# The last two results of a chain of four residual layers: x2 waited for group by group, eviction and stores by phase

## The chip, the core and the metric

The kernel runs on one core of a Trainium2 chip. The time is that of the device in microseconds (us), as the median of several executions; a trace of one profiled execution stands beside it. The core's engines run side by side, each through its own instruction queue, and meet at semaphores: TensorE (PE) multiplies, VectorE (DVE), ScalarE (ACT) and GpSimd (POOL) work on elements, SyncE (SP) issues the DMAs.

## The reference

There are 32 samples of 128 channels by 2048 positions in float32. Four residual layers follow each other. The first, third and fourth multiply each sample with a matrix of its own, mixed from eight matrices by a softmax over a small network on the sample's condition vector. The second is a convolution of nine taps in four groups of channels.

```python
def mixed(x, ...):                     # layers 0, 2 and 3
    att = softmax(net(embedding))
    agg_w = einsum('bk,koi->boi', att, weight[..., 0])
    agg_b = att @ bias_k
    return einsum('boi,bih->boh', agg_w, x) + agg_b[:, :, None]

def conv(x, ...):                      # layer 1
    out = conv_general_dilated(x, weight, window_strides=(1,), padding=[(4, 4)], feature_group_count=4)
    return out + einsum('nd,od->no', c, c_weight)[:, :, None] + bias[None, :, None]

x = x + mixed(x, L0)
x = x + conv(x, L1)
x = x + mixed(x, L2)
x = x + mixed(x, L3)
```

## The kernel before

The positions of a sample are laid out in four phases of 512 (`PH`, `T`), its channels in four groups of 32 (`G`). The identity of each residual is added to its matrix, and the last two mixed layers are multiplied into one matrix per sample. So each sample n passes three products on TensorE: `layer0_steps` (gives x1), `conv_steps` (gives x2), `out_steps` (gives the result y). Each operand is split into a high and a low part, and every product has three matmuls: high by high, low by high, high by low.

A matmul takes 32 rows of the array and 512 columns, and four of them, on different rows, run side by side. The four are called lanes: lane p computes phase p of x1 and of y, and group p of the convolution. Of a sample a lane does 12 matmuls for x1, 36 for x2 and 12 for y. `in_turn` writes the lanes' matmuls into TensorE's one queue, one of each lane in turn; lane g starts `LAG * g` = 2g turns late. At the end every lane runs its matmuls for y of sample 29, x2 of sample 31, y of sample 30 and y of sample 31. Ahead of the last, lane g lets 5 - 2g turns go by (`LAST_WAIT`): 5, 3, 1 and none.

The accumulators lie in PSUM, in two tensors of four banks: `aux_ps` for x1 and y, `cv_ps` for x2, and for y of sample 31 as well. For x2, ScalarE writes the high part of each group (`x2_hi`) and VectorE, behind it, the low part (`x2_lo`), which also frees the bank. Samples alternate between two such buffers. Ahead of a y, lane 0 waits until all four groups of x2 have their low parts (`x2_lo_done`); the other lanes stand behind it in the queue. The y of samples 0 to 30 are evicted by ScalarE, phase by phase (`evacuate_y`); of sample 31 ScalarE takes phases 0 and 2, VectorE 1 and 3.

A y is evicted into halves of `y_all`, two phases each, of which there are four in a ring. SyncE stores a half in one DMA of 512 KB when ScalarE has written both its phases (`store`), and the y of sample 31 in four DMAs of 256 KB, phase by phase (`store_last`). Its last instruction waits until all stores have landed.

Of the kernel before, what the change touches and what calls it, by code (L numbers as in the profile page):

```python
# [8 lines left out]
ALU = mybir.AluOpType  # L9
# [4 lines left out]
B = 32  # L14
L = 2048
K = 8
PH = 4
# [17 lines left out]
DMA = 16  # L35
PAIR = 2
QUAD = 4
HALVES = 2
PER = PH // HALVES
YBUFS = 4  # L40
CONV_A = 18
LAG = 2
LAST_WAIT = 5

# [20 lines left out]
def cond_resid_kernel(nc, x, net, consts, mix, bias, conv, c_weight, w3, out):  # L67
    with ExitStack() as ctx:  # L68
# [18 lines left out]
        y_all = sb("y_all", [P, YBUFS, PER, T])  # L87
# [12 lines left out]
        e_all = sb("e_all", [P, B])  # L100
# [69 lines left out]
        cv_ps = banks("cv_ps", G)  # L170

        aux_ps = banks("aux_ps", G)
# [93 lines left out]
        @block.sync  # L266
        def _(sp):
            def load_half(n, h):
                sp.dma_start(x_sb[n % 2][:, PER * h:PER * (h + 1)],
                             x[n, :, PER * h:PER * (h + 1), :]).then_inc(x_first[h], DMA)  # L270

            def load(n):

                wait(sp, x_lo_done, HALVES * (n - 1))
                sp.dma_start(x_sb[n % 2][:], x[n]).then_inc(x_loaded[n % 2], DMA)

            def save(src, scratch, first, last, saved):

                sp.dma_start(scratch[first:last].rearrange("q p x -> p q x"),
                             src[:, PAIR * first:PAIR * last, :].rearrange("p (q n) m -> p q (n m)",  # L280
                                                                           n=PAIR)).then_inc(saved, DMA)

            def replicate(scratch, dst, loaded, pair, phases):

                for p in phases:
                    sp.dma_start(dst[rows(p), pair % 2].rearrange("c g n m -> c g (n m)"),
                                 scratch[pair].rearrange("(g c) x -> c g x", g=G)).then_inc(loaded[pair % 2], DMA)

            def replicate_a0(pair, phases):
                if pair < B // PAIR:  # L290
                    sp.wait_ge(a0_saved[min(pair, 1)], DMA)
                    wait(sp, a0_split, 2 * PAIR * (pair - 1))
                    replicate(a0_dram, a0_rep, a0_rep_loaded, pair, phases)

            def replicate_m(pair, phases):
                if pair < B // PAIR:
                    sp.wait_ge(m_saved[min(PAIR * pair // QUAD, 1)], DMA)
                    wait(sp, m_split, 2 * PAIR * (pair - 1))
                    replicate(m_dram, m_rep, m_rep_loaded, pair, phases)

            def store_last(p):
                k = HALVES * (B - 1) + p // PER
                if p % 2 == 0:
                    sp.wait_ge(y_out, PH * (B - 1) + p // 2 + 1)
                else:
                    sp.wait_ge(last_out, p // 2 + 1)
                sp.dma_start(out[B - 1, :, p, :], y_all[:, k % YBUFS, p % PER]).then_inc(stored[k % YBUFS], DMA)

            def store(n, h):
                k = HALVES * n + h  # L310
                sp.wait_ge(y_out, PH * n + PER * (h + 1))
                sp.dma_start(out[n, :, PER * h:PER * (h + 1), :], y_all[:, k % YBUFS]).then_inc(stored[k % YBUFS], DMA)


            sp.dma_start(net_sb[:, :N_W1], net[:, :N_W1]).then_inc(net_loaded, DMA)
            sp.dma_start(net_sb[:, N_W1:], net[:, N_W1:]).then_inc(net2_loaded, DMA)
            sp.dma_start(mix_f[0], mix[:, 0]).then_inc(mix_loaded[0], DMA)
            sp.dma_start(consts_sb[:], consts).then_inc(consts_loaded, DMA)
            sp.dma_start(cw_sb[:], c_weight).then_inc(c_weight_loaded, DMA)
            for n in range(1, NL):  # L320
                sp.dma_start(mix_f[n], mix[:, n]).then_inc(mix_loaded[n], DMA)
            sp.dma_start(bias_sb[:], bias.rearrange("k (n m) -> k n m", n=NL)).then_inc(bias_loaded, DMA)
            load_half(0, 0)
            load_half(0, 1)
            sp.dma_start(w3_sb, w3.rearrange("p (k m) -> p k m", k=K)).then_inc(e_loaded, DMA)
            sp.dma_start(conv_f[:], conv).then_inc(conv_loaded, DMA)
            sp.wait_ge(d_ready, 1)
            sp.dma_start(d_dram, d_sb[:]).then_inc(d_saved, DMA)

            sp.wait_ge(*mix_taken(NOG - 2))  # L330
            sp.wait_ge(*mix_taken(NOG - 1))
            save(a0_all, a0_dram, 0, 1, a0_saved[0])
            replicate_a0(0, range(PH))
            load(1)
            save(a0_all, a0_dram, 1, B // PAIR, a0_saved[1])
            load(2)
            sp.wait_ge(d_saved, DMA)
            for p in range(PH):
                sp.dma_start(d_all[rows(p)], d_dram.rearrange("(g c) b -> c g b", g=G)).then_inc(d_loaded, DMA)

            sp.wait_ge(mix_made, MIXES)
            replicate_a0(1, range(PH))
            sp.wait_ge(m_out, 1)
            save(m_all, m_dram, 0, QUAD // PAIR, m_saved[0])

            sp.wait_ge(e_made, 1)
            sp.wait_ge(bias_out, 1)
            replicate_m(0, range(PH))
            load(3)
            sp.wait_ge(m_out, B // QUAD)  # L350
            save(m_all, m_dram, QUAD // PAIR, B // PAIR, m_saved[1])
            for n in range(B):
                part = range(PER * (n % 2), PER * (n % 2 + 1))
                replicate_a0(n // 2 + 2, part)
                replicate_m(n // 2 + 1, part)
                if n + 4 < B:
                    load(n + 4)
                if 0 <= n - 1 < B - 1:
                    store(n - 1, 0)
                    store(n - 1, 1)  # L360
            for p in range(PH):
                store_last(p)
            for j in range(YBUFS):

                parts = HALVES * B // YBUFS + (j in [(HALVES * (B - 1) + h) % YBUFS for h in range(HALVES)])
                sp.wait_ge(stored[j], DMA * parts)

        @block.tensor
        def _(pe):
# [138 lines left out]
            def out_steps(n, p):  # L508

                if p == 0:  # L510
                    pe.wait_ge(m_split, 2 * (n + 1))
                    pe.wait_ge(x2_lo_done, PH * (n + 1))
                if n + 2 < B:
                    pe.wait_ge(x1_lo_done, PH * (n + 2) + p + 1)
                elif n + 2 == B:
                    pe.wait_ge(y_out, PH * (n - 1) + p + 1)
                i, steps = 0, 3 * G
                for g in range(G):
                    for w, a in ((m_hi, x2_hi), (m_lo, x2_hi), (m_hi, x2_lo)):
                        mm = pe.matmul(out_bank(n, p), w[n % 2][rows(p), g, :], a[n % 2][rows(p), g, :],  # L520
                                       start=(i == 0), stop=(i == steps - 1))
                        i += 1
                        if i == steps:
                            mm.then_inc(y_done, 1)
                        yield

            def lane(g):

                for _ in range(LAG * g):
                    yield  # L530
                for n in range(B - 1):
                    yield from layer0_steps(n + 1, g)
                    conv = conv_steps(n, g)
                    if 0 < n < B - 2:
                        yield from itertools.islice(conv, CONV_A)
                        yield from out_steps(n - 1, g)
                    yield from conv

                yield from out_steps(B - 3, g)
                yield from conv_steps(B - 1, g)  # L540
                yield from out_steps(B - 2, g)
                for _ in range(LAST_WAIT - LAG * g):
                    yield
                yield from out_steps(B - 1, g)

            def in_turn(quads, steps=None):
# [30 lines left out]
        def _(act):  # L577
# [71 lines left out]
                    evacuate_y(n - 1)  # L649
            evacuate_y(B - 3)  # L650
            x2_out(B - 1)
            evacuate_y(B - 2)

            evacuate_y(B - 1, range(0, PH, 2))

        @block.gpsimd
# [64 lines left out]
        def _(dve):  # L721
# [97 lines left out]
            for n in range(B + 1):  # L819
# [4 lines left out]
                if 2 < n + 2 < B:  # L824
                    split_x(n + 2, 0)
                    split_x(n + 2, 1)
            for p in range(1, PH, 2):
                k = HALVES * (B - 1) + p // PER
                dve.wait_ge(stored[k % YBUFS], DMA * (k // YBUFS))
                dve.wait_ge(y_done, PH * (B - 1) + p + 1)  # L830
                nc.vector.tensor_scalar(y_all[:, k % YBUFS, p % PER, :], cv_ps[:, p, :], e_all[:, B - 1:B], None,
                                        ALU.add).then_inc(last_out, 1)


_INS = ["x", "net", "consts", "mix", "bias", "conv", "c_weight", "w3"]
# [62 lines left out]
```

## Time and profile before

| | us |
|---|---|
| median of 3 runs | 485.5 (485.44 to 485.59) |
| the profiled execution itself | 486.75 |
| its span, first to last instruction | 484.9 |

| engine | busy us | share of the span |
|---|---|---|
| TensorE, matmuls | 478.2 | 99% |
| VectorE | 318.3 | 66% |
| ScalarE | 249.9 | 52% |
| GpSimd | 150.7 | 31% |

The profile counts from the first instruction. The share of an engine is a mean over the whole span, and the change concerns its last ten microseconds, from 473 us on; what bounds that end has to be read from timelines there. Matmuls are pipelined, so their starts say more than their lengths. In the names that the trace prints, buffer numbers and kinds are left out: `x_hi` and `x_lo` stand for the parts of x, x1 and x2 alike, `m_hi` and `m_lo` for the last matrix, and which is meant is told by the line: L498 the convolution, L520 y, L611 and L765 the high and low part of x2, L621 and L831 ScalarE's and VectorE's eviction of y, L312 and L307 stores by half and by phase, L366 the wait for all stores. The chain of waits follows the engines and does not show the stores at the very end; these stand in the timeline of SyncE and in the DMA share of windows.

### The profile page before, as it was taken

To read this page: it belongs to the slowest core of one execution; us is meant where nothing else is said; L and a number is where in the kernel's file an instruction comes from. 1 tells how busy PE (TensorE), PEld (TensorE's weight loads), DVE (VectorE), ACT (ScalarE), POOL (GpSimd) and SP (SyncE) were. 2 spreads that over 40 slices of the span, in tenths; PEclk is the share of its full clock that TensorE was granted. 3 is DMA by queue.
4 is the path that set the end of the run, shared out by engine and by line. 5 is a ranking of instruction groups with operands and counts; after the bars stand their busy time and mean duration, and the time that the engine had idled before them with its cause. 6 is when DMAs were issued, how large, how long until landed. Compare 5 with 4: busy or idle time off the path is not lost.

```text
span 484.9 us, 17710 instructions
## 1 busy us (share of the span) xinstructions
PE 478.2 (99%) x8003; PEld 456.3 (94%) x8003; DVE 318.3 (66%) x407; ACT 249.9 (52%) x416; POOL 150.7 (31%) x151
## 2 busy tenths in 40 slices
PE   8999999999999999999999999999999999999995
PEld 8988999999999999999999999999999999999994
DVE  2647678767676876767687776767787676767423
ACT  3673454555444545554455455544545554445444
POOL 2935143324233222414331331434223242430010
PEclk9999999999999999999999999999999999999999
DMA  8697966775547477664646677475657657451224
GB/s 280 221 328 242 274 203 194 218 220 198 176 125 222 154 220 218 203 211 112 215 149 212 212 215 218 132 210 135 219 187 218 219 172 220 112 201 48 84 88 174
DMA packets 38955, 92.86 MB, mean 191 GB/s; under 512 B 4568, under 2 KB 25440, under 8 KB 34912
## 3 DMA queue, kind: packets, MB, share of 16 engines
q1 hardware_dynamic: 38880, 91.73, 60.2%
q8 instruction: 63, 1.03, 0.9%
q14 instruction: 12, 0.10, 0.1%
HBM read 53.95 MB, written 37.77 MB: 189 GB/s over the span
## 4 chain that ended last, share of the span: by engine, by line
PE 98%; DMA 1%; DVEq 0%; issue 0%; DVE 0%
PE cv_ps L498 59%; PE aux_ps L478 18%; PE aux_ps L520 15%; PE cv_ps L434 2%; PE cv_ps L421 1%; PE aux_ps L421 1%; PE cv_ps L520 1%; DMA m_rep<-in_net_dram 1%; PE aux_ps L456 0%; PE cv_ps L400 0%; PE aux_ps L375 0%; DVEq L68 0%; PE cv_ps L375 0%; PE aux_ps L445 0%; PE aux_ps L390 0%; PE aux_ps L393 0%
## 5 line engine op out<-in xcount | busy, mean ns | idle before, releaser
L498 PE MATMUL cv_ps<-x_hi,conv_lo 32*128 32x512 f32 x1536 | 288.3, 391 | 0.0
L498 PE MATMUL cv_ps<-x_hi,conv_hi 32*128 32x512 f32 x1536 | 287.9, 390 | 0.0
L498 PE MATMUL cv_ps<-x_lo,conv_hi 32*128 32x512 f32 x1536 | 287.9, 391 | 0.0
L498 PEld LDWEIGHTS cv_ps<-x_lo,conv_hi 32*128 32x128 f32 x1536 | 175.1, 184 | 3.5
L498 PEld LDWEIGHTS cv_ps<-x_hi,conv_lo 32*128 32x128 f32 x1536 | 174.9, 184 | 3.3
L498 PEld LDWEIGHTS cv_ps<-x_hi,conv_hi 32*128 32x128 f32 x1536 | 174.1, 183 | 4.1
L765 DVE SCALAR_TENSOR_TENSOR x_lo<-cv_ps,d_all,x_hi 128x512 fp32r<-128x512 f32 x128 | 87.2, 744 | 135.2 <-ACT x_hi L611 135.2
L621 ACT ACTIVATE y_all<-aux_ps,e_all 128x512 f32<-128x512 f32 x124 | 75.0, 689 | 133.8 <-PE aux_ps L520 133.8
L611 ACT ACTIVATE x_hi<-cv_ps,d_all 128x512 fp32r<-128x512 f32 x128 | 77.5, 689 | 67.9 <-PE cv_ps L498 67.9
L478 PE MATMUL aux_ps<-x_hi,a_hi 32*128 32x512 f32 x512 | 99.7, 391 | 0.0
L478 PE MATMUL aux_ps<-x_hi,a_lo 32*128 32x512 f32 x512 | 99.4, 388 | 0.0
L478 PE MATMUL aux_ps<-x_lo,a_hi 32*128 32x512 f32 x512 | 99.3, 389 | 0.0
L520 PE MATMUL aux_ps<-x_hi,m_hi 32*128 32x512 f32 x496 | 96.2, 388 | 0.0
L520 PE MATMUL aux_ps<-x_hi,m_lo 32*128 32x512 f32 x496 | 95.7, 388 | 0.0
L520 PE MATMUL aux_ps<-x_lo,m_hi 32*128 32x512 f32 x496 | 95.0, 385 | 0.0
L739 DVE TENSOR_TENSOR x_lo<-x_sb,x_hi 128x1024 fp32r<-128x1024 f32 x62 | 84.8, 1368 | 6.7 <-ACT x_hi L597 4.6
L756 DVE SCALAR_TENSOR_TENSOR x_lo<-aux_ps,c_all,x_hi 128x512 fp32r<-128x512 f32 x128 | 87.2, 745 | 2.1 <-ACT x_hi L603 0.5
L603 ACT ACTIVATE x_hi<-aux_ps,c_all 128x512 fp32r<-128x512 f32 x128 | 77.5, 691 | 13.8 <-PE aux_ps L478 13.8
L682 POOL CAST a_hi<-a_rep 128x512 fp32r<-128x512 f32 x32 | 25.1, 783 | 181.9 <-DMA a_rep<-a_pairs 115.8
L478 PEld LDWEIGHTS aux_ps<-x_hi,a_hi 32*128 32x128 f32 x512 | 58.6, 183 | 2.0
L478 PEld LDWEIGHTS aux_ps<-x_lo,a_hi 32*128 32x128 f32 x512 | 58.5, 183 | 1.8
L478 PEld LDWEIGHTS aux_ps<-x_hi,a_lo 32*128 32x128 f32 x512 | 58.7, 184 | 1.4
(103 smaller groups left out, 474.0 us busy)
## 6 DMA issues: line engine op xcount, KB each, us to landing
x_sb<-in_x_dram SPq DMA_DIRECT2D x31, 1024.0 KB, 6.5
out_dram<-y_all SPq DMA_DIRECT2D x62, 512.0 KB, 7.2
a_rep<-a_pairs SPq DMA_DIRECT2D x64, 128.0 KB, 7.0
m_rep<-m_pairs SPq DMA_DIRECT2D x64, 128.0 KB, 6.0
a_pairs<-a_all SPq DMA_DIRECT2D x1, 1920.0 KB, 12.4
m_pairs<-m_all SPq DMA_DIRECT2D x1, 1792.0 KB, 11.3
m_all<-in_mix_dram SPq DMA_DIRECT2D x2, 512.0 KB, 5.4
x_sb<-in_x_dram SPq DMA_DIRECT2D x2, 512.0 KB, 7.3
```

Of the source, the lines that this page charges most:

```text
L421: mm = pe.matmul(mix_ps[t % MIX_RING][:, P * j:P * (j + 1)], mix_f[layer][rows(c), G * h + j, :], spread[rows(c), layer].rearrange("p b o ...
L434: mm = pe.matmul(prep_ps[m % RING][:, P * k:P * (k + 1)], a23_all[0][:, n, :], a23_all[1][:, n, :], start=True, stop=True)
L478: mm = pe.matmul(aux_ps[:, p, :], w[n % 2][rows(p), g, :], a[rows(p), g % PER, :], start=(i == 0), stop=(i == steps - 1))
L498: mm = pe.matmul(cv_ps[:, g, :], w[rows(g), j, :], a[n % 2][rows(g), q, s:s + T], start=(i == 0), stop=(i == steps - 1))
L520: mm = pe.matmul(out_bank(n, p), w[n % 2][rows(p), g, :], a[n % 2][rows(p), g, :], start=(i == 0), stop=(i == steps - 1))
L603: nc.scalar.activation(x1_hi[n % 2][:, p, 1:T + 1], aux_ps[:, p, :], ACT.Identity, bias=c0_all[:, n:n + 1]).then_inc(x1_hi_done, 1)
L611: nc.scalar.activation(x2_hi[n % 2][:, g, :], cv_ps[:, g, :], ACT.Identity, bias=d_all[:, g, n:n + 1]).then_inc(x2_hi_done, 1)
L621: nc.scalar.activation(y_all[:, k % YBUFS, p % PER, :], bank[:, p, :], ACT.Identity, bias=e_all[:, n:n + 1]).then_inc(y_out, 1)
L682: nc.gpsimd.tensor_copy(a0_hi[n % 2][:], src).then_inc(a0_split, 1)
L739: nc.vector.tensor_tensor(lo, x_sb[n % 2][:, PER * h:PER * (h + 1)], hi.bitcast(F32), ALU.subtract).then_inc(x_lo_done, 1)
L756: nc.vector.scalar_tensor_tensor(x1_lo[n % 2][:, p, 1:T + 1], aux_ps[:, p, :], c0_all[:, n:n + 1], x1_hi[n % 2][:, p, 1:T + 1].bitcast(F32 ...
L765: nc.vector.scalar_tensor_tensor(x2_lo[n % 2][:, g, :], cv_ps[:, g, :], d_all[:, g, n:n + 1], x2_hi[n % 2][:, g, :].bitcast(F32), ALU.add, ...
```

## The change

The empty turns ahead of the last y go. In that y, lane 0 waits for x2's low parts one group at a time, as it comes to them, and lane p waits once, for groups 0 to p, since its bank in `cv_ps` is the one that group p of x2 was read from. VectorE evicts phases 1 and 3 of sample 30's y as well, after the last low parts of x2, and SyncE stores that y in four DMAs by phase.

```diff
--- before.py
+++ after.py
@@ -40,7 +40,6 @@
 YBUFS = 4
 CONV_A = 18
 LAG = 2
-LAST_WAIT = 5
 
 
 
@@ -298,13 +297,15 @@
                     wait(sp, m_split, 2 * PAIR * (pair - 1))
                     replicate(m_dram, m_rep, m_rep_loaded, pair, phases)
 
-            def store_last(p):
-                k = HALVES * (B - 1) + p // PER
+            def store_phase(n, p):
+
+                k = HALVES * n + p // PER
+                done = 2 * (n - (B - 2)) + p // 2 + 1
                 if p % 2 == 0:
-                    sp.wait_ge(y_out, PH * (B - 1) + p // 2 + 1)
+                    sp.wait_ge(y_out, PH * (B - 2) + done)
                 else:
-                    sp.wait_ge(last_out, p // 2 + 1)
-                sp.dma_start(out[B - 1, :, p, :], y_all[:, k % YBUFS, p % PER]).then_inc(stored[k % YBUFS], DMA)
+                    sp.wait_ge(last_out, done)
+                sp.dma_start(out[n, :, p, :], y_all[:, k % YBUFS, p % PER]).then_inc(stored[k % YBUFS], DMA)
 
             def store(n, h):
                 k = HALVES * n + h
@@ -355,15 +356,15 @@
                 replicate_m(n // 2 + 1, part)
                 if n + 4 < B:
                     load(n + 4)
-                if 0 <= n - 1 < B - 1:
+                if 0 <= n - 1 < B - 2:
                     store(n - 1, 0)
                     store(n - 1, 1)
-            for p in range(PH):
-                store_last(p)
+            for n in range(B - 2, B):
+                for p in range(PH):
+                    store_phase(n, p)
             for j in range(YBUFS):
 
-                parts = HALVES * B // YBUFS + (j in [(HALVES * (B - 1) + h) % YBUFS for h in range(HALVES)])
-                sp.wait_ge(stored[j], DMA * parts)
+                sp.wait_ge(stored[j], DMA * (HALVES * B // YBUFS + 1))
 
         @block.tensor
         def _(pe):
@@ -509,13 +510,20 @@
 
                 if p == 0:
                     pe.wait_ge(m_split, 2 * (n + 1))
-                    pe.wait_ge(x2_lo_done, PH * (n + 1))
+                    if n < B - 1:
+                        pe.wait_ge(x2_lo_done, PH * (n + 1))
                 if n + 2 < B:
                     pe.wait_ge(x1_lo_done, PH * (n + 2) + p + 1)
                 elif n + 2 == B:
                     pe.wait_ge(y_out, PH * (n - 1) + p + 1)
                 i, steps = 0, 3 * G
                 for g in range(G):
+                    if n == B - 1:
+
+                        if p == 0:
+                            pe.wait_ge(x2_lo_done, PH * n + g + 1)
+                        elif g == 0:
+                            pe.wait_ge(x2_lo_done, PH * n + p + 1)
                     for w, a in ((m_hi, x2_hi), (m_lo, x2_hi), (m_hi, x2_lo)):
                         mm = pe.matmul(out_bank(n, p), w[n % 2][rows(p), g, :], a[n % 2][rows(p), g, :],
                                        start=(i == 0), stop=(i == steps - 1))
@@ -539,8 +547,6 @@
                 yield from out_steps(B - 3, g)
                 yield from conv_steps(B - 1, g)
                 yield from out_steps(B - 2, g)
-                for _ in range(LAST_WAIT - LAG * g):
-                    yield
                 yield from out_steps(B - 1, g)
 
             def in_turn(quads, steps=None):
@@ -649,8 +655,7 @@
                     evacuate_y(n - 1)
             evacuate_y(B - 3)
             x2_out(B - 1)
-            evacuate_y(B - 2)
-
+            evacuate_y(B - 2, range(0, PH, 2))
             evacuate_y(B - 1, range(0, PH, 2))
 
         @block.gpsimd
@@ -824,12 +829,14 @@
                 if 2 < n + 2 < B:
                     split_x(n + 2, 0)
                     split_x(n + 2, 1)
-            for p in range(1, PH, 2):
-                k = HALVES * (B - 1) + p // PER
-                dve.wait_ge(stored[k % YBUFS], DMA * (k // YBUFS))
-                dve.wait_ge(y_done, PH * (B - 1) + p + 1)
-                nc.vector.tensor_scalar(y_all[:, k % YBUFS, p % PER, :], cv_ps[:, p, :], e_all[:, B - 1:B], None,
-                                        ALU.add).then_inc(last_out, 1)
+            for n in range(B - 2, B):
+                bank = cv_ps if n == B - 1 else aux_ps
+                for p in range(1, PH, 2):
+                    k = HALVES * n + p // PER
+                    dve.wait_ge(stored[k % YBUFS], DMA * (k // YBUFS))
+                    dve.wait_ge(y_done, PH * n + p + 1)
+                    nc.vector.tensor_scalar(y_all[:, k % YBUFS, p % PER, :], bank[:, p, :], e_all[:, n:n + 1], None,
+                                            ALU.add).then_inc(last_out, 1)
 
 
 _INS = ["x", "net", "consts", "mix", "bias", "conv", "c_weight", "w3"]
```

On TensorE, where y of sample 31 begins (`x2_hi1`, `m_hi1` and `cv_ps` are sample 31's, `x2_hi0`, `m_hi0` and `aux_ps` sample 30's), before the change:

```order
L520 MATMUL aux_ps<-x2_hi0,m_hi0 128x512
L520 MATMUL aux_ps<-x2_hi0,m_lo0 128x512
L520 MATMUL cv_ps<-x2_hi1,m_hi1 128x512 [waits x2_lo_done,m_split]
L520 MATMUL cv_ps<-x2_hi1,m_hi1 128x512 x2
L520 MATMUL aux_ps<-x2_lo0,m_hi0 128x512
L520 MATMUL cv_ps<-x2_hi1,m_lo1 128x512 x3
L520 MATMUL cv_ps<-x2_hi1,m_hi1 128x512
L520 MATMUL cv_ps<-x2_lo1,m_hi1 128x512 x3
L520 MATMUL cv_ps<-x2_hi1,m_lo1 128x512
L520 MATMUL cv_ps<-x2_hi1,m_hi1 128x512 x3
```

and with it:

```order
L528 MATMUL aux_ps<-x2_hi0,m_lo0 128x512
L528 MATMUL aux_ps<-x2_lo0,m_hi0 128x512
L528 MATMUL cv_ps<-x2_hi1,m_hi1 128x512 [waits x2_lo_done,m_split]
L528 MATMUL aux_ps<-x2_hi0,m_lo0 128x512
L528 MATMUL aux_ps<-x2_lo0,m_hi0 128x512
L528 MATMUL aux_ps<-x2_hi0,m_hi0 128x512
L528 MATMUL cv_ps<-x2_hi1,m_lo1 128x512
L528 MATMUL aux_ps<-x2_lo0,m_hi0 128x512
L528 MATMUL aux_ps<-x2_hi0,m_hi0 128x512
L528 MATMUL aux_ps<-x2_hi0,m_lo0 128x512
L528 MATMUL cv_ps<-x2_lo1,m_hi1 128x512
L528 MATMUL cv_ps<-x2_hi1,m_hi1 128x512 [waits x2_lo_done]
```

The first matmul of sample 31 came with two more of its kind behind sample 30's last but one matmul; now it stands right behind the other lanes' running ones, and the two samples alternate.

On VectorE, the end of its queue, before:

```order
L756 SCALAR_TENSOR_TENSOR x1_lo1<-aux_ps,c0_all,x1_hi1 128x512 [waits x1_hi_done] x4
L765 SCALAR_TENSOR_TENSOR x2_lo0<-cv_ps,d_all,x2_hi0 128x512 [waits x2_hi_done] x4
L765 SCALAR_TENSOR_TENSOR x2_lo1<-cv_ps,d_all,x2_hi1 128x512 [waits x2_hi_done] x4
L831 TENSOR_SCALAR y_all<-cv_ps,e_all 128x512 [waits y_done,stored2]
L831 TENSOR_SCALAR y_all<-cv_ps,e_all 128x512 [waits y_done,stored3]
```

and with the change:

```order
L761 SCALAR_TENSOR_TENSOR x1_lo1<-aux_ps,c0_all,x1_hi1 128x512 [waits x1_hi_done] x4
L770 SCALAR_TENSOR_TENSOR x2_lo0<-cv_ps,d_all,x2_hi0 128x512 [waits x2_hi_done] x4
L770 SCALAR_TENSOR_TENSOR x2_lo1<-cv_ps,d_all,x2_hi1 128x512 [waits x2_hi_done] x4
L838 TENSOR_SCALAR y_all<-aux_ps,e_all 128x512 [waits y_done,stored0]
L838 TENSOR_SCALAR y_all<-aux_ps,e_all 128x512 [waits y_done,stored1]
L838 TENSOR_SCALAR y_all<-cv_ps,e_all 128x512 [waits y_done,stored2]
L838 TENSOR_SCALAR y_all<-cv_ps,e_all 128x512 [waits y_done,stored3]
```

Two evictions of sample 30 (`aux_ps`) stand between the last low parts of x2 and the two evictions of sample 31.

On SyncE, the end of its queue, before (the six stores of 128x1024 are those of samples 28, 29 and 30):

```order
L312 DMA out_dram<-y_all 128x1024 [waits y_out] x6
L307 DMA out_dram<-y_all 128x512 [waits y_out]
L307 DMA out_dram<-y_all 128x512 [waits last_out]
L307 DMA out_dram<-y_all 128x512 [waits y_out]
L307 DMA out_dram<-y_all 128x512 [waits last_out]
```

and with the change:

```order
L313 DMA out_dram<-y_all 128x1024 [waits y_out] x4
L308 DMA out_dram<-y_all 128x512 [waits y_out]
L308 DMA out_dram<-y_all 128x512 [waits last_out]
L308 DMA out_dram<-y_all 128x512 [waits y_out]
L308 DMA out_dram<-y_all 128x512 [waits last_out]
L308 DMA out_dram<-y_all 128x512 [waits y_out]
L308 DMA out_dram<-y_all 128x512 [waits last_out]
L308 DMA out_dram<-y_all 128x512 [waits y_out]
L308 DMA out_dram<-y_all 128x512 [waits last_out]
```

Sample 30's two stores have become four, which wait in turn for ScalarE (`y_out`) and VectorE (`last_out`), and stand ahead of those of sample 31.

## Rows read from the trace of the kernel before

**Rows 1.** The profile page: its head, busy time by engine, chain by engine.

```profile
span 484.9 us, 17710 instructions
PE 478.2 (99%) x8003; PEld 456.3 (94%) x8003; DVE 318.3 (66%) x407; ACT 249.9 (52%) x416; POOL 150.7 (31%) x151
PE 98%; DMA 1%; DVEq 0%; issue 0%; DVE 0%
```

**Rows 2.** Chain of waits from 473.8 us on: start us, us, what.

```profile
...
476.84 2.58 PE cv_ps L520 x39
...
479.48 0.20 DVE y_all L831
...
479.77 1.12 DVEq L68
```

**Rows 3.** Timeline of TensorE: start us, us, engine, line, operation, out<-in, shape.

```profile
472.55 0.39 PE L520 MATMUL aux_ps<-x_hi,m_hi 32*128 32x512 f32 x1
...
472.78 0.39 PE L520 MATMUL aux_ps<-x_hi,m_lo 32*128 32x512 f32 x1
...
475.75 0.39 PE L520 MATMUL aux_ps<-x_hi,m_hi 32*128 32x512 f32 x1
475.98 0.38 PE L520 MATMUL aux_ps<-x_hi,m_lo 32*128 32x512 f32 x1
476.33 0.50 PE L520 MATMUL cv_ps<-x_hi,m_hi 32*128 32x512 f32 x3
...
476.68 0.40 PE L520 MATMUL cv_ps<-x_hi,m_hi 32*128 32x512 f32 x1
...
478.95 0.41 PE L520 MATMUL cv_ps<-x_lo,m_hi 32*128 32x512 f32 x3
...
479.24 0.38 PE L520 MATMUL cv_ps<-x_lo,m_hi 32*128 32x512 f32 x1
```

**Rows 4.** Timelines of VectorE and ScalarE; in brackets the idle time before.

```profile
473.46 0.75 DVE L765 SCALAR_TENSOR_TENSOR x_lo<-cv_ps,d_all,x_hi 128x512 fp32r<-128x512 f32 x1 [8.39 <-ACT x_hi L611]
...
475.44 0.74 DVE L765 SCALAR_TENSOR_TENSOR x_lo<-cv_ps,d_all,x_hi 128x512 fp32r<-128x512 f32 x1
...
475.53 0.69 ACT L621 ACTIVATE y_all<-aux_ps,e_all 128x512 f32<-128x512 f32 x1 [0.37 <-PE aux_ps L520]
...
479.43 0.69 ACT L621 ACTIVATE y_all<-cv_ps,e_all 128x512 f32<-128x512 f32 x1 [1.48 <-PE cv_ps L520]
...
479.48 0.75 DVE L831 TENSOR_SCALAR y_all<-cv_ps,e_all 128x512 f32<-128x512 f32 x1 [3.29 <-PE cv_ps L520]
...
480.14 0.74 DVE L831 TENSOR_SCALAR y_all<-cv_ps,e_all 128x512 f32<-128x512 f32 x1
```

**Rows 5.** Timeline of SyncE's DMA issues, and its waits (total, times, longest).

```profile
477.98 0.33 SPq L312 DMA_DIRECT2D out_dram<-y_all  x1
...
480.14 0.33 SPq L307 DMA_DIRECT2D out_dram<-y_all  x1
...
480.52 0.43 SPq L307 DMA_DIRECT2D out_dram<-y_all  x1
...
481.50 0.46 SPq L307 DMA_DIRECT2D out_dram<-y_all  x1
...
SPq L366 <- DMA out_dram<-y_all: 2.5, 2, 1.4
```

**Rows 6.** Windows: length, busy by engine, granted clock, DMA share, GB/s.

```profile
477.75:479.75 2.00, 1.87 (x32) 1.40 (x25) 0.27 (x1) 0.52 (x2) 0.00 (x0) 1.00 1.03 422
480.75:481.00 0.25, 0.00 (x0) 0.00 (x0) 0.14 (x1) 0.00 (x0) 0.00 (x0) 1.00 0.10 41
481.00:483.50 2.50, 0.00 (x0) 0.00 (x0) 0.00 (x0) 0.00 (x0) 0.00 (x0) 1.00 1.05 393
482.25:482.50 0.25, 0.00 (x0) 0.00 (x0) 0.00 (x0) 0.00 (x0) 0.00 (x0) 1.00 1.10 336
483.50:483.75 0.25, 0.00 (x0) 0.00 (x0) 0.00 (x0) 0.00 (x0) 0.00 (x0) 1.00 0.62 221
```

## Prediction

> **What bounds the kernel now.** I read the page first. TensorE (PE) is busy 99% of the 484.9 us span, and 98% of the chain that ended last is TensorE [rows 1]. The change touches none of the work on TensorE up to the second last result, so only the last ten microseconds can move. There I read the chain of waits, then the timelines of TensorE, the two evicting engines and the store queue.
>
> The chain stays on TensorE until 479.42, and passes through VectorE's (DVE's) two evictions at the end [rows 2]. After that comes what this view leaves out: the stores. I use "turn" for one matmul in each of the four lanes, y30 and y31 for the last but one and the last result, and "phase" for a quarter of a result (128x512).
>
> TensorE: y30's first matmul starts at 472.55 and the lane's next at 472.78, so a turn is 0.23 us. At 475.75 and 475.98 only the last lane is left. Then comes the start of y31 at 476.33, 0.35 after the row before it, and its next turn at 476.68, again 0.35 later; y31's last matmuls start at 478.95 (three lanes) and 479.24 (the fourth) [rows 3]. So the three leading lanes, held back, finish together with each other and one turn before the last. All four phases of y31 therefore ask for eviction at once: ScalarE (ACT) and VectorE both begin 0.5 us behind, and VectorE's second one runs from 480.14 to 480.88 [rows 4].
>
> Stores: the four of y31 are issued from 480.14, 480.52, (one between) and 481.50 [rows 5]; SyncE spends 0.33 to 0.46 us on each, so the last is issued 0.62 after its data is there. The DMA engines begin on them at 480.97 (a share of 0.10 in the slice that ends at 481.00 is 0.025 us), and run full at 393 GB/s until 483.65 (0.62 of the slice from 483.50) [rows 6]. That is 2.68 us for four stores of 262,144 bytes, 0.67 each. SyncE's waits for them add 2.5 us to the end of the last issue, 481.96, which gives 484.46: 0.81 behind the last byte. The remaining 0.44 to 484.9 is the program's end. So the end is a train of four stores that starts when y31's FIRST phase is issued; the time of the last phase decides only if it comes more than 2 us behind the first.
>
> **The change part by part.**
>
> Lanes not held back. Five, three and one empty turns go; no matmul is added or removed. In the trace the first lane starts y30 at 472.55, needs 12 turns for it and 12 for y31, so its last matmul starts 23 x 0.23 later, at 477.84 instead of 478.95. The last lane's end is not tied to the hold-back: from its row at 475.98, eleven turns into its y30, thirteen turns of 0.23 lead to 478.97, against 479.24. The 0.27 is the two gaps of 0.35 at y31's start, 0.12 too long each. This term is outside the sum, because the store train covers it.
>
> Waits on x2 by group. One wait for all four groups becomes seven: four on lane 0, one on each other lane. VectorE writes x2's low parts from 473.46 to 476.18, one each 0.66 us [rows 4], so the groups are there at 474.21, 474.87, 475.53 and 476.18. Lane 0 asks at 475.31, 476.00, 476.69 and 477.38; the others' first matmuls come at 475.31 or later (group 1), at 475.75, where the trace shows the last lane alone (group 2), and two turns after 475.98, at 476.44 (group 3). The narrowest margin is 0.22. Behind a waiting matmul stand all the lanes' matmuls of TensorE's one queue, and behind these the evictions. The price of a satisfied wait: y30's own start has such waits and keeps 0.23 per turn [rows 3], which says 0; the start of y31, which really waited, lost 0.12 and 0.12. Bounds for seven waits: 0 to 1.68. I take 0, the nearest case, since all seven are satisfied when they are reached.
>
> Evictions. ScalarE's four for y30 become two, at no change in kind; VectorE takes phases 1 and 3 at 0.75 us instead of ScalarE's 0.69 [rows 4]. VectorE is free at 476.18, ScalarE's first runs 475.53 to 476.22 as now. Phase 1 then ends by 476.9, phase 2 by 476.9, phase 3 by 477.6. Now y30's second store is issued at 477.98 [rows 5]. Both engines are free again when y31's first phase is ready at 478.32 (0.48 behind the last matmul's start, as 479.43 is behind 478.95). The cover holds as long as they are, and a late one would cost what it is late, at most one eviction, 0.75.
>
> Stores. Two stores of 512 KB become four of 256 KB, two more issues at 0.33 to 0.46 each. Nothing but stores is queued on SyncE here. The first of y30 is issued at 476.24 instead of 476.83, its bytes flow 0.83 later (as 480.97 behind 480.14), and four at 0.67 end at 479.75. Bounds for one store: 0.62 at the 422 GB/s of y30's large stores now, 0.78 at 336, the slowest full slice [rows 6]. I take 0.67, measured on the same shape.
>
> The sum. y31's first phase: ready 478.32, evicted 479.01, issued 479.03, bytes from 479.86, just after y30's end at 479.75. The other three are issued by about 479.5, 479.9 and 480.4, each before the train needs it. The train ends at 479.86 + 2.68 = 482.54, the wait at + 0.81 = 483.35, the span at + 0.44 = 483.8 instead of 484.9: 1.1 us less. The profiled execution itself took 486.75, which would become 485.65; it is 1.25 above the median of the runs, so I take the difference to the median: 485.5 - 1.1 = 484.4 us.
>
> By the Trainium skill's page "DMA: Bandwidth & Descriptors", section "Where 436 GB/s comes from", the HBM side holds a core to about 358 GB/s between HBM and SBUF; an estimate from it is 0.73 us per store, a gapless train of eight from 477.07 to 482.9 and 484.75 us in all. This trace disagrees: 393 and 422 GB/s in these stores [rows 6].
>
> **The rivals.**
>
> A. Eight small stores drain more slowly than the four now. The train from 477.07 is then gapless. At 0.78 each (the 336 GB/s slice) it ends at 483.31, 0.34 earlier than now: 485.15. For it: twice the packets on y30, and the stores now lie beside TensorE and both evictors. Against it: y30's stores lie beside these now and run at 422. What the Trainium skill's "DMA: Bandwidth & Descriptors" says of the HBM side is this rival at a milder price.
>
> B. The other side: each of the seven waits costs TensorE what the start of y31 costs now, 0.24. Being in one queue, all seven come before lane 0's last turn, so y31's first phase, and the train, come 1.68 later: 485.5 - 1.1 + 1.7 = 486.1, slower. It decides from 0.16 a wait (1.1 / 7), and shows as slower from 0.30. For it: the two gaps of 0.35 [rows 3]. Against it: those followed a wait that was not satisfied, while y30's waits left the turn at 0.23. At 0.11 a wait the gain would shrink to 0.3: 485.2.
>
> C. The store train does not bind. If transfers run at 422 GB/s or the queue passes small stores in less, the last store decides: evicted by 480.2, issued at 480.4 against 481.50. The train at 0.62 ends at 479.86 + 2.48 = 482.34, and without a train, 480.4 + 0.83 + 0.67 = 481.9: 483.75 to 484.2 us.
>
> D. The change doesn't do what it says: lane 0 cannot run ahead, since its matmuls stand in one queue with the other lanes' and these are bound to y30's last turns. Then y31's phases end together as now, and only the TensorE gap of 0.24 goes: 485.3. Against it: in y30 the lanes already end apart, single-lane turns at 475.75 and 475.98 prove it.
>
> **How the numbers follow.** Forecast 0.60, own range 484.0 to 484.8; A 0.13; B 0.06, half of it at less than the full price; C 0.14; D 0.07. What a measurement can tell from no change is 0.2%, 0.97 us, so faster means below 484.53. Of the forecast's 0.60 some 0.48 lies there, and nearly all of C: together 0.62. Slower than 486.47 needs B beyond its price: 0.03. The rest, 0.35, is within. The range, 483.7 to 485.2, takes in C, A and D's near part, and leaves out B and the far ends.
>
> **What would show it.** Right: a first lane whose last matmul starts near 477.85; four y31 evictions spread over some 1.5 us, ScalarE's first near 478.3; eight stores of 256 KB, the fifth issued near 479.0, and the DMA engines busy almost without a break from 477.1 to 482.5; the last row of TensorE near 479.0. Wrong: gaps of 0.35 at each x2 wait (B); y31's evictions starting together (D); DMA slices below 350 GB/s (A); a break in the DMA between y30 and y31 of more than 0.3 us, which would mean that lane 0 came later than its turns say.

## The result

The changed kernel takes 484.25 us (median of 9 runs, 483.91 to 484.62), the one before 485.5 us (9 runs beside it); the ratio is 0.9972, 95% interval 0.9964 to 0.998, which is 1.36 us less (0.97 to 1.75). 484.4 was predicted. On a second chip job the ratio was 0.9974 (0.9965 to 0.9984).

The spans of the two profiles differ by 2.4 us, 484.9 against 482.5, and that is not all the change's. A row of the load stage shows it: ScalarE's eviction of the mixed matrices, before, in the changed kernel, and in a variant of the changed kernel that differs from it only in the order of the last stores. The columns are those of [rows 4].

```profile
17.66 0.60 ACT L585 ACTIVATE y_all<-cv_ps 128x512 f32<-128x512 f32 x1 [1.55 <-PE cv_ps L421]
```

```profile
16.35 0.60 ACT L591 ACTIVATE y_all<-cv_ps 128x512 f32<-128x512 f32 x1 [0.52 <-PE cv_ps L422]
```

```profile
17.65 1.09 ACT L591 ACTIVATE y_all<-cv_ps 128x512 f32<-128x512 f32 x2 [1.55 <-PE cv_ps L422]
```

Executions of the same code part here by 1.3 us, 450 us ahead of the changed instructions. So I count every time below from ScalarE's first eviction of the last sample's x2, which no edit moves. It starts at 472.74 before and 471.56 after:

```profile
472.74 0.69 ACT L611 ACTIVATE x_hi<-cv_ps,d_all 128x512 fp32r<-128x512 f32 x1 [5.91 <-PE cv_ps L498]
```

```profile
471.56 0.69 ACT L617 ACTIVATE x_hi<-cv_ps,d_all 128x512 fp32r<-128x512 f32 x1 [5.91 <-PE cv_ps L499]
...
477.07 0.69 ACT L627 ACTIVATE y_all<-cv_ps,e_all 128x512 f32<-128x512 f32 x1 [1.10 <-PE cv_ps L528]
...
477.43 0.75 DVE L838 TENSOR_SCALAR y_all<-cv_ps,e_all 128x512 f32<-128x512 f32 x1 [0.86 <-PE cv_ps L528]
...
477.88 0.69 ACT L627 ACTIVATE y_all<-cv_ps,e_all 128x512 f32<-128x512 f32 x1
...
478.54 0.75 DVE L838 TENSOR_SCALAR y_all<-cv_ps,e_all 128x512 f32<-128x512 f32 x1 [0.35 <-PE cv_ps L528]
```

From that eviction to the end of the span are 484.9 - 472.74 = 12.16 us before and 482.5 - 471.56 = 10.94 after: 1.22 us, the timed difference. (The two other profiles of these kernels give 12.14 and 10.97; spans are printed to 0.1 us, so such a distance is good to some 0.05.) The four evictions of y31, which before began 6.69 to 7.40 us behind the mark, two and two [rows 4], now come at 5.51, 5.87, 6.32 and 6.98.

TensorE in the changed kernel, columns as in [rows 3]:

```profile
474.09 0.38 PE L528 MATMUL cv_ps<-x_hi,m_hi 32*128 32x512 f32 x1
...
474.32 0.38 PE L528 MATMUL cv_ps<-x_hi,m_lo 32*128 32x512 f32 x1
...
474.45 0.38 PE L528 MATMUL cv_ps<-x_hi,m_hi 32*128 32x512 f32 x1
...
474.55 0.38 PE L528 MATMUL cv_ps<-x_lo,m_hi 32*128 32x512 f32 x1
...
474.77 0.38 PE L528 MATMUL cv_ps<-x_hi,m_hi 32*128 32x512 f32 x1
...
476.58 0.48 PE L528 MATMUL cv_ps<-x_lo,m_hi 32*128 32x512 f32 x2
...
478.04 0.38 PE L528 MATMUL cv_ps<-x_lo,m_hi 32*128 32x512 f32 x1
```

y31 begins 2.53 us behind the mark instead of 3.59, lane 0's turns in it (474.09, 474.32, 474.55, 474.77) are 0.23 apart from the first on, across its second wait at 474.77, and the gaps of 0.35 are gone. But its last matmul starts 6.48 behind the mark, where it was 6.50.

The first and the last store of each result on SyncE, the wait for all of them, and the DMA engines in windows (columns as in [rows 5, 6]):

```profile
475.06 0.33 SPq L308 DMA_DIRECT2D out_dram<-y_all  x1
...
476.60 0.42 SPq L308 DMA_DIRECT2D out_dram<-y_all  x1
...
477.78 0.33 SPq L308 DMA_DIRECT2D out_dram<-y_all  x1
...
479.32 0.33 SPq L308 DMA_DIRECT2D out_dram<-y_all  x1
...
SPq L367 <- DMA out_dram<-y_all: 2.3, 2, 1.2
```

```profile
476.00:478.50 2.50, 2.43 (x30) 1.86 (x22) 1.32 (x2) 1.31 (x2) 0.00 (x0) 1.00 1.05 395
478.50:478.75 0.25, 0.00 (x0) 0.00 (x0) 0.21 (x1) 0.06 (x1) 0.00 (x0) 1.00 0.71 262
478.75:481.25 2.50, 0.00 (x0) 0.00 (x0) 0.54 (x1) 0.00 (x0) 0.00 (x0) 1.00 1.06 389
481.25:481.50 0.25, 0.00 (x0) 0.00 (x0) 0.00 (x0) 0.00 (x0) 0.00 (x0) 1.00 0.37 131
```

The eight stores run full from y30's first to y31's last, with one break of 0.07 us between the two results (a share of 0.71 in a slice of 0.25). By the share of 0.37 in the last slice the train ends at 481.34, 9.78 behind the mark against 10.91 by the same reading.

### The profile page after: what moved, and what is told of

Same layout as the page of the kernel before. It is cut to its first block, busy times and chain, and to the rows that moved or that the text cites. A ratio compares the mean times of both kernels' runs of the same rounds, so it can differ in the third digit from the quotient of the medians.

```text
span 482.5 us, 17714 instructions
## 1 busy us (share of the span) xinstructions
PE 476.7 (99%) x8003; PEld 472.3 (98%) x8003; DVE 321.0 (67%) x409; ACT 249.0 (52%) x414; POOL 152.3 (32%) x151
## 4 chain that ended last, share of the span: by engine, by line
PE 98%; DMA 0%; DVE 0%; issue 0%; DVEq 0%
PE cv_ps L499 56%; PE aux_ps L479 18%; PE aux_ps L528 17%; PE cv_ps L435 2%; PE cv_ps L422 1%; PE aux_ps L422 1%; PE cv_ps L528 1%; DMA m_rep<-in_net_dram 0%; PE aux_ps L457 0%; PE cv_ps L401 0%; PE aux_ps L376 0%; PE cv_ps L376 0%; DVE y_all L838 0%; PE aux_ps L391 0%; PE aux_ps L446 0%
## 5 line engine op out<-in xcount | busy, mean ns | idle before, releaser
L499 PE MATMUL cv_ps<-x_hi,conv_lo 32*128 32x512 f32 x1536 | 322.5, 391 | 0.0
L499 PE MATMUL cv_ps<-x_hi,conv_hi 32*128 32x512 f32 x1536 | 322.2, 389 | 0.0
L499 PE MATMUL cv_ps<-x_lo,conv_hi 32*128 32x512 f32 x1536 | 322.0, 391 | 0.0
L499 PEld LDWEIGHTS cv_ps<-x_hi,conv_lo 32*128 32x128 f32 x1536 | 202.6, 183 | 0.4
L499 PEld LDWEIGHTS cv_ps<-x_hi,conv_hi 32*128 32x128 f32 x1536 | 202.5, 183 | 0.4
L499 PEld LDWEIGHTS cv_ps<-x_lo,conv_hi 32*128 32x128 f32 x1536 | 202.4, 184 | 0.3
L479 PE MATMUL aux_ps<-x_hi,a_hi 32*128 32x512 f32 x512 | 115.5, 391 | 0.3 <-issue 0.3
L528 PE MATMUL aux_ps<-x_hi,m_hi 32*128 32x512 f32 x496 | 112.0, 387 | 0.0
L528 PE MATMUL aux_ps<-x_hi,m_lo 32*128 32x512 f32 x496 | 111.6, 387 | 0.0
L528 PE MATMUL aux_ps<-x_lo,m_hi 32*128 32x512 f32 x496 | 111.3, 384 | 0.0
```

The source lines that it names most:

```text
L479: mm = pe.matmul(aux_ps[:, p, :], w[n % 2][rows(p), g, :], a[rows(p), g % PER, :], start=(i == 0), stop=(i == steps - 1))
L499: mm = pe.matmul(cv_ps[:, g, :], w[rows(g), j, :], a[n % 2][rows(g), q, s:s + T], start=(i == 0), stop=(i == steps - 1))
```

## The experiments

Theory: the end is set by a train of stores that starts with y31's first phase. Rivals: y31's last phase sets it; y30's smaller stores and split eviction bring the gain; the waits have a price. Each run is given with its ratio to the kernel before on the same chip, and with "tail", the time from the mark to the end of the span, in its profile (12.15 before, 10.95 after).

**A second profile of the kernel before.**

> The kernel before once more, for a second profile. The profile of before took 486.75 us, 1.25 above its median, and all of its timeline up to the last two results lies 1.2 us behind that of the changed kernel from the first 18 us on. Theory: that profiled execution lost 1.2 us in the load stage; this one has a span near 483.6 us, its x2 of the last sample starts near 471.6, its last issue near 480.3. Rival: the changed kernel is faster in its first part as well; the span is near 484.9 again.

The span was 484.9 again, the load stage late as in the first, the mark at 472.76, so the expectation of 483.6 missed. The rival's reading of it fails too: the variant shown above has the changed kernel's first part and is late by as much. Both profiles of before fell into the late course, and most of the changed kernel's did not. The timed difference, 1.36 us (0.97 to 1.75), leaves room for at most half a microsecond of a systematic one beside the tail's 1.2. What decides the course in the load stage stays open.

**TensorE's part alone:** lanes not held back and waits by group; y30 evicted and stored as before.

```diff
...
+                        if p == 0:
+                            pe.wait_ge(x2_lo_done, PH * n + g + 1)
+                        elif g == 0:
+                            pe.wait_ge(x2_lo_done, PH * n + p + 1)
...
-                for _ in range(LAST_WAIT - LAG * g):
-                    yield
```

> The kernel before, with only TensorE's part of the change: no empty turns, x2 waited for by group; y30 is still evicted by ScalarE alone and stored in two DMAs of 512 KB. Train theory (the end is set by a gapless train of stores that starts with y31's first phase): y31's first phase is issued near 479.0 on the clock of the trace before, but y30's two large stores still hold the DMA engines until 480.15, so the train ends at 480.15 + 2.68 = 482.83 instead of 483.65: 0.8 us less, ratio 0.9983, about 484.7 us. Rival, the last phase's eviction and issue decide: the last issue moves from 481.50 to about 480.5, the whole 1.0 to 1.2 us, as with the full change. Rival, the gain comes from the stores of y30: no change.

Ratio 0.9987 (0.9978 to 0.9996), tail 11.38: 0.77 us of the 1.2, as the train theory said. In this profile the mark itself stands at 478.82, six microseconds later than in the kernel before, and counting from it takes that out. y31's first eviction is as early as in the changed kernel, 5.51 behind the mark, but y30's large stores hold the DMA engines until y31's can begin:

```profile
478.82 0.69 ACT L616 ACTIVATE x_hi<-cv_ps,d_all 128x512 fp32r<-128x512 f32 x1 [5.91 <-PE cv_ps L498]
...
484.33 0.69 ACT L626 ACTIVATE y_all<-cv_ps,e_all 128x512 f32<-128x512 f32 x1 [0.29 <-PE cv_ps L527]
```

```profile
485.00:488.75 3.75, 0.56 (x4) 0.13 (x1) 1.25 (x2) 0.71 (x2) 0.00 (x0) 0.78 1.04 399
```

**The stores' part alone:** y30 by both engines and by phase; TensorE's order as before.

```diff
...
+                    pe.wait_ge(x2_lo_done, PH * (n + 1))
...
-                            pe.wait_ge(x2_lo_done, PH * n + g + 1)
...
+                for _ in range(5 - LAG * g):
+                    yield
                 yield from out_steps(B - 1, g)
```

> The changed kernel with TensorE's part undone: five, three and one empty turns and one wait for all of x2 are back; VectorE evicts y30's odd phases and y30 is stored by phase. Train theory: y31's four phases come together at 479.4 as before, the first store is issued at 480.14, the DMA engines are idle ahead of it, nothing is gained: 485.5 us within 0.1, ratio 1.000. Rival, the smaller stores and the split eviction bring the gain: 0.5 to 1.2 us less. Rival, twice the issues cost something: 0.1 to 0.4 us more.

Ratio 1.0007 (0.9999 to 1.0016), tail 12.13: nothing. The smaller stores end y30 earlier, and the DMA engines then have nothing to move until y31's first store, which still comes late:

```profile
478.75:479.50 0.75, 0.00 (x0) 0.00 (x0) 0.75 (x2) 0.68 (x2) 0.00 (x0) 1.00 0.00 0
479.75:482.25 2.50, 0.00 (x0) 0.00 (x0) 0.00 (x0) 0.00 (x0) 0.00 (x0) 1.00 1.05 394
```

So the second part is worth 0 alone and 0.4 us behind the first. How much of the 0.4 is the split eviction and how much the smaller stores was not separated.

**No empty turns, but one wait for all of x2.**

```diff
                 if p == 0:
-                    if n < B - 1:
-                        pe.wait_ge(x2_lo_done, PH * (n + 1))
+                    pe.wait_ge(x2_lo_done, PH * (n + 1))
...
-                        if p == 0:
-                            pe.wait_ge(x2_lo_done, PH * n + g + 1)
-                        elif g == 0:
-                            pe.wait_ge(x2_lo_done, PH * n + p + 1)
...
```

> The changed kernel with one wait for all four groups of x2 ahead of y31, as before, and no empty turns. Train theory with TensorE's one queue: lane 0's first matmul of y31 stands at 476.2 instead of 475.3, and the other lanes' last matmuls of y30 behind it, so y31's first phase and the train come 0.9 us later; of the 1.1 to 1.2 us some 0.2 to 0.3 is left: ratio 0.9995, about 485.25 us. Rival, the group waits matter little (lanes run on by themselves while lane 0 waits): 484.3 to 484.6 us.

Ratio 1.0003 (0.9994 to 1.0012), tail 12.08: 0.07 is left instead of 0.2 to 0.3. TensorE as a whole stands for 0.9 us, with y30's other lanes behind the waiting matmul, and y31's first eviction begins 6.66 behind the mark, as in the kernel before:

```profile
475.12 0.46 PE L521 MATMUL cv_ps<-x_hi,m_hi 32*128 32x512 f32 x1 [0.90 <-DVE x_lo L763]
```

```profile
471.52 0.69 ACT L610 ACTIVATE x_hi<-cv_ps,d_all 128x512 fp32r<-128x512 f32 x1 [5.91 <-PE cv_ps L499]
...
478.18 0.69 ACT L620 ACTIVATE y_all<-cv_ps,e_all 128x512 f32<-128x512 f32 x1 [1.06 <-PE cv_ps L521]
```

So the missing empty turns pay only with the group waits. The converse, group waits with the five, three and one empty turns kept, was not run.

**First or last lane late by two turns.**

```diff
+                for _ in range(2 * (g == 3)):     # and g == 0 in the other run
+                    yield
                 yield from out_steps(B - 1, g)
```

> The changed kernel with two empty turns ahead of the LAST lane's matmuls of y31. On the clock of the trace before, the last phase is then evicted near 480.9 and issued near 480.95 instead of 480.5; its bytes could flow from 481.8, which is when the train of stores gets to it (479.86 + 3 x 0.67 = 481.9). Train theory: nothing or at most 0.1 us is lost against the changed kernel, 484.2 to 484.35 us, ratio to before 0.997 to 0.9975. Rival, the last phase sets the end: two turns of 0.23 are lost, 484.7 us, ratio 0.9983.

> The changed kernel with two empty turns ahead of the FIRST lane's matmuls of y31; the last lane stays. Train theory: y31's first phase is issued 0.46 us later and the train with it, 484.7 us, ratio to before 0.9983. Rival, the last phase sets the end: nothing is lost, 484.25 us, ratio 0.9974.

Last lane: 484.13 us, ratio 0.9979 (0.9968 to 0.9989), tail 11.00. The changed kernel itself in the same job took 484.15 us and had a tail of 10.97, with its last store issued 7.57 behind the mark, while the first profile of it had 7.76 and 10.94, and this run 7.72. So the last phase moves by 0.2 us from one run to another and the end does not follow. Whether the two turns moved it at all can't be told from this.

First lane: 484.35 us, ratio 0.9978 (0.9969 to 0.9987), tail 10.99. It did not test the train: y31's first matmul started 2.53 behind the mark and its first eviction 5.53, as if the two turns were not there.

```profile
479.11 0.69 ACT L619 ACTIVATE x_hi<-cv_ps,d_all 128x512 fp32r<-128x512 f32 x1 [5.91 <-PE cv_ps L499]
...
484.64 0.69 ACT L629 ACTIVATE y_all<-cv_ps,e_all 128x512 f32<-128x512 f32 x1 [1.39 <-PE cv_ps L528]
```

```profile
481.64 0.38 PE L528 MATMUL cv_ps<-x_hi,m_hi 32*128 32x512 f32 x1
```

A place two turns later in TensorE's queue was not a later start here.

**Sixteen waits instead of seven.**

```diff
-                        if p == 0:
-                            pe.wait_ge(x2_lo_done, PH * n + g + 1)
-                        elif g == 0:
-                            pe.wait_ge(x2_lo_done, PH * n + p + 1)
+                        pe.wait_ge(x2_lo_done, PH * n + max(g, p) + 1)
```

> The changed kernel with sixteen waits on x2's groups in y31 instead of seven: every lane waits ahead of every group, and all nine added ones are satisfied when reached. If a satisfied wait on TensorE costs nothing: 484.25 us, as the changed kernel. If each costs what a turn lost at y31's start before, 0.12 to 0.24 us: 1.1 to 2.2 us more, 485.3 to 486.4 us.

484.33 us, ratio 0.9978 (0.9967 to 0.9988), tail 10.96. The first eviction of y31, with 12 of the 16 waits ahead of it in the queue (five of the nine added), comes 5.51 behind the mark, the same to 0.01 us. The other three come up to 0.24 later than in the first profile of the changed kernel and 0.33 to 0.49 later than in the second. The waits are not the reason in the second lane: it was late when it began y31 (474.65, which is 3.11 behind this profile's mark at 471.54, against 2.89 in the first profile), ahead of its first added wait, and its twelve turns, three of them behind added waits, are still 0.23 apart (2.50 us for eleven steps):

```profile
474.65 0.38 PE L525 MATMUL cv_ps<-x_hi,m_hi 32*128 32x512 f32 x1
...
477.15 0.38 PE L525 MATMUL cv_ps<-x_lo,m_hi 32*128 32x512 f32 x1
```

The price of 0.12 to 0.24 per wait is excluded, and the timed 0.2 above the control is within the intervals.

**The changed kernel again,** as the control of that job.

> The changed kernel once more, on the same chip as the three others, to compare with them: 484.25 us within 0.2, ratio to before 0.9974.

484.15 us (9 runs), ratio 0.9974.

**Another phase first.** This starts the train later without touching anything ahead of it.

```diff
-                for p in range(PH):
+                for p in (1, 0, 2, 3) if n == B - 1 else range(PH):
                     store_phase(n, p)
```

> The changed kernel, but SyncE stores y31's phases in the order 1, 0, 2, 3 instead of 0, 1, 2, 3; nothing else moves. Two empty turns ahead of the first lane had not made its phase later in the trace, so that run did not test what it was meant to; here the train itself is started later. Phase 1 is evicted 0.42 us after phase 0 (6.62 against 6.20 behind the last sample's first x2 eviction). Train theory: the first issue moves from 6.22 to about 6.64, the DMA engines have a break of 0.4 us, and the span is 0.4 us longer than the changed kernel's: distance from that eviction to the end 11.35 instead of 10.95, time near 484.6. Rival, the last phase sets the end: it stays fourth and in time, distance 10.95, nothing lost.

484.58 us, ratio 0.9979 (0.997 to 0.9987), tail 11.12.

```profile
472.68 0.69 ACT L617 ACTIVATE x_hi<-cv_ps,d_all 128x512 fp32r<-128x512 f32 x1 [5.90 <-PE cv_ps L499]
...
479.06 0.33 SPq L308 DMA_DIRECT2D out_dram<-y_all  x1
...
480.41 0.46 SPq L308 DMA_DIRECT2D out_dram<-y_all  x1
```

In this profile phase 1 was evicted nearer to phase 0, so the first issue came at 6.38 instead of 6.22: 0.16 later; the tail is 0.17 longer (0.1 to 0.2, with spans printed to 0.1), although the last issue, at 7.73, is no later than the 7.76 of the first profile. (It is 0.16 later than the 7.57 of the second, so this comparison parts first from last only against the first profile.) The break of the DMA engines between the two results grows with it. In a slice of 0.30 us that starts 6.97 behind the mark, the share was 0.78 in the first profile of the changed kernel and is 0.28 here, a break of 0.07 and of 0.22:

```profile
478.53:478.83 0.30, 0.00 (x0) 0.00 (x0) 0.29 (x1) 0.03 (x1) 0.00 (x0) 1.00 0.78 294
```

```profile
479.65:479.95 0.30, 0.00 (x0) 0.00 (x0) 0.30 (x1) 0.00 (x0) 0.00 (x0) 1.00 0.28 96
```

The size expected, 0.4, was too large, the mechanism held. The timed 0.4 against the control is within the intervals.

**Last lane late by eight turns,** by the edit above with 8 in place of 2.

> The changed kernel with eight empty turns ahead of the last lane's matmuls of y31 instead of none (two cost nothing). Its last matmul then starts up to 1.8 us later, the phase is issued near 9.2 instead of 7.6 to 7.8 behind the last sample's first x2 eviction, later than the train can use (8.3). Train theory with its bound: bytes from 10.0 to 10.7, end at about 11.9, 0.9 to 1.0 us of the 1.25 given back: time 485.1 to 485.25. If the last phase had set the end already in the changed kernel: the whole 1.6 to 1.8 us, 485.9 to 486.0.

484.45 us, ratio 0.9981 (0.9972 to 0.999), tail 11.39.

```profile
471.21 0.69 ACT L619 ACTIVATE x_hi<-cv_ps,d_all 128x512 fp32r<-128x512 f32 x1 [5.91 <-PE cv_ps L499]
...
479.97 0.33 SPq L308 DMA_DIRECT2D out_dram<-y_all  x1
```

```profile
480.20:480.75 0.55, 0.00 (x0) 0.00 (x0) 0.00 (x0) 0.00 (x0) 0.00 (x0) 1.00 0.28 104
480.75:481.25 0.50, 0.00 (x0) 0.00 (x0) 0.00 (x0) 0.00 (x0) 0.00 (x0) 1.00 0.90 352
```

Now the last store is issued 8.76 behind the mark, 1.0 to 1.2 later, the DMA engines have a break of some 0.4 us ahead of it, and the tail grows by 0.43. Here the last phase sets the end, and the 0.6 to 0.8 that were not lost are the room it has in the changed kernel. The eight turns cost the lane 1.0 to 1.2 us, not 1.8, so the expected 0.9 to 1.0 was too large.

## Why the prediction was right

All on the clock of the trace before, the changed kernel's times with 1.18 added.

| step | predicted | measured |
|---|---|---|
| lane 0 begins y31 | 475.31 | 475.27 |
| y31's first eviction | 478.32 | 478.25 |
| y31's first issue | 479.03 | 478.96 |
| its last issue | 480.4 | 480.50 |
| the train ends | 482.54 | 482.52 |
| wait for stores ends | 483.35 | 483.13 |
| gain | 1.1 | 1.22 |

- TensorE's part, the hold-back together with the one wait, was what delayed y31's first phase: shown, by undoing it (1.0007) and by doing it alone (0.9987). The share of each is not shown. Dropping the empty turns alone gained next to nothing (1.0003), and two empty turns put back cost lane 0 nothing, so the group waits may do most of it; they were not run with all the empty turns kept.
- The seven waits at nothing: shown in lane 0's turns of 0.23, and with sixteen waits by the first eviction and the second lane's turns. The first of the bounds was right, rival B is out.
- The train, not the last phase: shown from both sides, by a last issue that moves 0.2 without effect, a first issue that moves 0.16 and takes the break and the tail with it, and a last issue that decides only once it is 0.6 to 0.8 us later. Over all the runs, ten of the twelve profiles end 4.71 to 4.77 us behind y31's first issue, whether the last issue follows the first by 1.34 or by 1.57; counted from the last issue, the same ten spread over 3.16 to 3.41. The two others are the ones that the train theory sets apart: y30's large stores in the way (5.15), and the last lane late by eight turns (5.17, the last issue 2.54 behind the first). Rival C is out.
- Small stores at 0.67 each: 389 and 395 GB/s in the train, no break above 0.07 us. Rival A is out. The 358 GB/s of the Trainium skill's page "DMA: Bandwidth & Descriptors", section "Where 436 GB/s comes from", does not hold for these stores; the measurement decides.
- Rival D, no running ahead: out, since y31 begins 1.06 us earlier.
- Mis-sized: the last byte to the end of the wait, predicted 0.81, was 0.61 (479.65 + 2.3 - 481.34), and the program's end behind it 0.55 instead of 0.44; together this is the tenth by which the gain came out larger. Waits and spans are printed to 0.1, so neither part is sure to better than that. And TensorE's end, put outside the sum at 0.27 earlier (two gaps 0.12 too long make 0.24), was 0.02 earlier in one profile of the changed kernel and 0.30 in the other; neither moved the end.

## What to carry to other kernels

At the end of a kernel whose last outputs leave together, look at when the transfer queue starts, not only at when the last result is ready: with equal stores, each longer than the spacing of the results (here 0.67 us against 0.36 to 0.66), the first store sets the end. Lanes that finish one after the other feed such a queue earlier at no cost in work. In one instruction queue their waits must then be split as finely as they are staggered, or the first of them stops all (0.9 us here). Smaller stores for what goes ahead pay only once the queue would otherwise run into them: 0 alone, 0.4 us here behind the other part.

## What was unexpected of the hardware

Matmuls of different lanes do not keep the spacing that their places in TensorE's queue suggest. Two empty turns ahead of lane 0 left its first matmul where it was (2.53 us behind the mark in both), and eight ahead of the last lane moved its last store by 1.0 to 1.2 us where eight turns of 0.23 are 1.84. In the queue the second lane enters y31 two turns behind lane 0, 0.46 us; the second lane to begin started 0.36 behind it in the first profile of the changed kernel (474.45 against 474.09), 0.57 with sixteen waits, and 0.05 in the second profile of the changed kernel:

```profile
473.87 0.38 PE L528 MATMUL cv_ps<-x_hi,m_hi 32*128 32x512 f32 x1
...
473.92 0.38 PE L528 MATMUL cv_ps<-x_hi,m_hi 32*128 32x512 f32 x1
```

What sets the start of a lane stays open. In the load stage, executions of one kernel differ by 1.3 us, and a span or a single profile carries that to the end; only distances from a mark behind it compare.
